# A graph layer and a routed feed-forward layer on one core: 768 instead of 640 target nodes by counting

**Profiler page.** One profiled execution on the slowest core, in us unless ns is written; L12 is line 12 of the kernel. 1 busy time (PEld: TensorE's weight loads), 2 busy tenths in 40 slices (PEclk: granted clock), 3 DMA queues, 4 the chain that ended last, 5 costly groups with the idle time before them and its releaser, 6 DMA issues.

```text
span 833.5 us, 8769 instructions
## 1 busy us (share of the span) xinstructions
PE 714.2 (86%) x2829; PEld 412.1 (49%) x2829; DVE 406.9 (49%) x1303; ACT 307.7 (37%) x596; POOL 465.3 (56%) x850
## 2 busy tenths in 40 slices
PE   3989987798888899887968999999996399969986
PEld 1666762243544454443523565655652147437655
DVE  6659679978476546541134150342432115204375
ACT  1433449857364544520313324332230032222511
POOL 5000007777677667677776776666777677666000
PEclk9989998999999999998989999999997589979999
DMA  9211122132333333354333333233333333333004
GB/s 263 73 50 52 51 88 74 54 91 81 94 94 88 91 89 95 89 190 147 92 89 92 88 92 91 86 91 96 88 95 91 93 92 89 91 95 89 1 1 154
DMA packets 40994, 76.07 MB, mean 91 GB/s; under 512 B 8991, under 2 KB 26416, under 8 KB 40944
## 3 DMA queue, kind: packets, MB, share of 16 engines
q0 software_dynamic: 20832, 56.91, 23.7%
q1 hardware_dynamic: 19296, 17.77, 6.5%
q10 hardware_dynamic: 816, 0.79, 0.4%
HBM read 65.69 MB, written 9.75 MB: 91 GB/s over the span
## 4 chain that ended last, share of the span: by engine, by line
PE 39%; POOL 37%; issue 14%; DMA 6%; DVE 3%; ACT 1%; SPq 0%; DVEq 0%; POOLq 0%
POOL ring L866 36%; PE BIG L1096 13%; PE SM L1167 7%; PE BIG L1055 5%; DMA ring<-message_table,rowT 5%; PE AG L1260 4%; PE SM L1066 3%; PE AG L1066 2%; PE BIG L1036 2%; POOL pause_out L858 1%; PE SM L1142 1%; PE BIG L1083 1%; DMA X<-in_x 1%; DVE oh_key L1491 0%; DVE ve L1328 0%
## 5 line engine op out<-in xcount | busy, mean ns | idle before, releaser
L866 POOL DMA_INDIRECT ring<-message_table,rowT x434 | 441.9, 1018 | 252.6 <-issue 125.5
L1260 PE MATMUL AG<-ring,onehot 128*128 128x512 f16 x594 | 155.9, 405 | 64.0 <-DMA ring<-message_table,rowT 64.0
L1563 DVE TENSOR_SCALAR oh_key<-iota,lists 128x500 f16<-128x500 f16 (+4 forms) x359 | 107.9, 350 | 65.9 <-PE BIG L1230 64.7
L1260 PEld LDWEIGHTS AG<-ring,onehot 128*128 128x128 f16 x594 | 66.1, 117 | 142.2 <-DMA ring<-message_table,rowT 79.6
L1230 PE MATMUL BIG<-oh_key,oh_row 128*128 128x500 f16 (+4 forms) x359 | 100.4, 374 | 22.5 <-DVE oh_key L1563 11.1
L1605 DVE TENSOR_TENSOR onehot<-dst,iota_b 128x512 f16<-128x512 f16 (+3 forms) x163 | 63.0, 419 | 88.6 <-PE AG L1260 88.0
L1167 PE MATMUL SM<-half_b,late 128*128 128x256 f32 x400 | 93.7, 382 | 0.6 <-ACT late L1006 0.6
L1167 PEld LDWEIGHTS SM<-half_b,late 128*128 128x128 f32 x400 | 74.4, 190 | 18.0 <-issue 5.7
L1096 PE MATMUL BIG<-fT,half_a 128*128 128x512 f32 (+1 forms) x192 | 80.9, 576 | 0.8 <-issue 0.8
L1096 PE MATMUL BIG<-half_b,half_a 128*128 128x512 f32 (+2 forms) x200 | 73.0, 521 | 0.5 <-ACT half_b L976 0.5
L1230 PEld LDWEIGHTS BIG<-oh_key,oh_row 128*128 128x128 f16 x359 | 30.1, 99 | 75.2 <-DVE oh_key L1563 37.7
(11 more groups left out here) (178 smaller groups left out, 735.9 us busy)
## 6 DMA issues: line engine op xcount, KB each, us to landing
ring<-message_table,rowT POOLq DMA_INDIRECT x434, 2.8
message_table<-late SPq DMA_DIRECT2D x10, 512.0 KB, 3.7
out<-X SPq DMA_DIRECT2D x24, 128.0 KB
X<-in_x SPq DMA_DIRECT2D x4, 512.0 KB, 6.0
half_a<-in_f SPq DMA_DIRECT2D x1, 1024.0 KB, 7.8
half_b<-in_f SPq DMA_DIRECT2D x1, 1024.0 KB, 5.7
message_table<-late SPq DMA_DIRECT2D x2, 384.0 KB, 2.9
half_a<-in_w_ih_t SPq DMA_DIRECT2D x1, 768.0 KB, 4.3
```

What stands on the lines that cost most here:

```text
L866: nc.gpsimd.indirect_dma_start(ring[:, to * W:(to + 1) * W], None, table, bass.IndirectOffsetOnAxis(ap=rowT[:, t:t + 1], axis=0)).then_inc ...
L1260: mm = nc.tensor.matmul(AG[b % 2][:, :], hot[:, :, i], ring[:, to:to + W], start=(c == FIRST_OF[b] and i == lo), stop=(c == LAST_OF[b] and ...
L1563: nc.vector.tensor_scalar(oh_key[:, t % KR * 512:t % KR * 512 + k * A], iota16[:, 0:k * A], keyT[:, t:t + 1], None, ALU.is_equal).then_inc ...
```

**Old kernel.**

- median of 3 runs: 837.37 us (831.51 to 839.04)
- the profiled execution: 835.29 us, span 833.5 us
- PE busy: 714.2 us, 86% of the span
- POOL busy: 465.3 us, 56%
- DVE / ACT busy: 406.9 us / 307.7 us
- chain that ended last: PE 39%, POOL 37%, issue 14%, DMA 6%
- counting and gathering side by side: about 125 to 385 us
- gathering beside the dense layers: to about 768 us

**Computes.**

```python
n = layernorm(x)
S = n[src]                                   # one row per edge
msgs = where(rel == r, relu(relu(S @ W[r].T + b[r]) @ W[r].T + b[r]), ...)   # r = 0, 1
agg = segment_sum(msgs, dst, 3125)           # sum of messages per target node
gates = agg @ W_ih.T + b_ih + b_hh           # i, f, g, o
hn = sigmoid(o) * tanh(sigmoid(i) * tanh(g))
x = x + (relu(relu(hn @ W1.T + b1) @ W2.T + b2) @ W3.T + b3)
m = layernorm(x)
w = m @ wr + br                              # one weight per node
y = (gelu(m @ w1 + b1) @ w2 + b2) * w        # kept for the 1561 nodes of highest w
x = x + m + where(selected, y, 0)
```

**Change tried.** HOT goes from 5 to 6 and NK from 8 to 10. The constants that follow from these two by the formulas of the file: counted tiles 359 to 393, windows 105 to 139 (windows of one tile 3 to 37), slots 1024 to 1280, dense matmuls 400 to 500, gathered tiles 434 to 400 (COLD 348 to 382), quads 109 to 100, pauses 27 to 24, chunks 163 to 152, chunk matmuls 594 to 549, 0/1 matrices of `choose` 11 to 15. The two blocks 4 and 5 get their sums in `fifth`, side by side in one bank (4 matmuls before, 9 after); `aggT 0` needs slot blocks 0 to 5 instead of 0 to 6. Sums of slot blocks 8 and 9 lie in `agg_ring` until then. The 0/1 matrices lie partly in `oh_row`, the window lows in another place. Where more than two windows would begin within four tiles (ten such places), PE's bank wait is split: for the windows of the next two tiles at t % 4 == 1, and for those of the two after at t % 4 == 3. AB, RING0, RQ and the planner's costs stay.

```diff
-    HOT = 5
+    HOT = 6
-    NK = 8
+    NK = 10
...
-        if hi > RING0 * P:
-            CHOSEN[1, k] = (max(lo, RING0 * P), hi)
+        for o in range(HOT - RING0):
+            if lo < (RING0 + o + 1) * P and hi > (RING0 + o) * P:
+                CHOSEN[1 + o, k] = ((RING0 + o) * P, (RING0 + o + 1) * P)
...
-        win_low = half_a[:, 2 * TW + 384 + NK * P:2 * TW + 384 + NK * P + TH]
+        win_low = half_b[:, 2048 + TW:2048 + TW + TH]
...
-            return more_sums[:, k - 4, :] if k < 7 else agg_ring[:, 0, :]
+            return agg_ring[:, NK - 1 - k, :] if k >= NK - (HOT - RING0) else more_sums[:, k - 4, :]
...
-                    nc.scalar.activation(agg(HOT - 1), big("fifth", s)[:, 0:D], ACT.Copy).then_inc(big_free, 1)
+                    nc.scalar.activation(agg_ring[:, 0:HOT - RING0, :].rearrange("p t d -> p (t d)"), big("fifth", s)[:, 0:(HOT - RING0) * D], ACT.Copy).then_inc(big_free, 1)
...
+                    for o in range(HOT - RING0):
+                        mine = [k for k in range(NK) if (1 + o, k) in CHOSEN]
+                        for k in mine:
+                            last = nc.tensor.matmul(b[:, o * D:(o + 1) * D], chosen[1 + o, k], slot_sums(k), start=(k == mine[0]),
+                                                    stop=(k == mine[-1]), skip_group_check=True)
...
+            def starting(t, m):
+                return [n for n in range(NWIN) if t < WINS[n][0] <= t + m]
...
-                    ahead = [n for n in range(j, NWIN) if t < WINS[n][0] <= t + 4]
+                    ahead = starting(t, 4)
+                    if len(ahead) > 2:
+                        ahead = starting(t, 2)
                     if ahead:
                         pe.wait_ge(big_free, at[("big", "window", ahead[-1])] - 3)
                 elif t + 1 < TH:
                     q = (t + 1) // 4
+                    if len(starting(t - 2, 4)) > 2 and starting(t, 2):
+                        pe.wait_ge(big_free, at[("big", "window", starting(t, 2)[-1])] - 3)
                     pe.wait_ge(rows_by_dve if by_dve(q) else rows_by_act, q // 2 + 1)
```

More of the change, by code:

```diff
@@ L174, in build @@
             CHOSEN[0, k] = (lo, min(hi, RING0 * P))
-        if hi > RING0 * P:
-            CHOSEN[1, k] = (max(lo, RING0 * P), hi)
-    assert HOT == RING0 + 1 and RING0 * P <= 512
+        for o in range(HOT - RING0):
+            if lo < (RING0 + o + 1) * P and hi > (RING0 + o) * P:
+                CHOSEN[1 + o, k] = ((RING0 + o) * P, (RING0 + o + 1) * P)
+    assert RING0 < HOT <= RING0 + 2 and RING0 * P <= 512
     CHUNKS = sorted((q, b) for b in range(HOT, NB) for q in range((first_tile(b) - COLD) // 4, (end_tile(b) - 1 - COLD) // 4 + 1))
@@ L242, in build @@
         span_t = half_a[:, 2 * TW:2 * TW + TH]
-        slot_row = half_a[:, 2 * TW + 384:2 * TW + 384 + NK * P]
-        win_low = half_a[:, 2 * TW + 384 + NK * P:2 * TW + 384 + NK * P + TH]
-        assert TH <= 384 and 2 * TW + 384 + NK * P + TH <= KC * 3 * D + KC * H
+        slot_row = half_a[:, 2 * TW + TH:2 * TW + TH + NK * P]
+        win_low = half_b[:, 2048 + TW:2048 + TW + TH]
+        assert 2 * TW + TH + NK * P <= KC * 3 * D + KC * H and 2048 + TW + TH <= HC * D + KC * 512 + 4 * D
         ring = sb("ring", [P, RQ * 4 * W], F16)
@@ L278, in agg @@
             return agg_ring[:, (b - RING0) % AB, :]
-        more_sums = sb("more_sums", [P, 3, D])
+        more_sums = sb("more_sums", [P, NK - 4 - (HOT - RING0), D])
         def slot_sums(k):
@@ L284, in slot_sums @@
                 return fT[:, :, :].rearrange("p c n -> p (c n)")[:, k * D:(k + 1) * D]
-            return more_sums[:, k - 4, :] if k < 7 else agg_ring[:, 0, :]
-        chosen, used = {}, 0
+            return agg_ring[:, NK - 1 - k, :] if k >= NK - (HOT - RING0) else more_sums[:, k - 4, :]
+        chosen, used = {}, [0, 0]
         for (o, k), (lo, hi) in CHOSEN.items():
-            chosen[o, k] = oh_key[:, used:used + 2 * (hi - lo)].bitcast(F32)
-            used += 2 * (hi - lo)
-        assert used <= KR * 512
+            n = 1 if o and used[1] < RR * 4 * P else 0
+            home = (oh_key, oh_row)[n]
+            chosen[o, k] = home[:, used[n]:used[n] + 2 * (hi - lo)].bitcast(F32)
+            used[n] += 2 * (hi - lo)
+        assert used[0] <= KR * 512 and used[1] <= RR * 4 * P
         def feat(t):
@@ L1113, in phase @@
                 elif kind == "fifth":
-                    mine = [k for k in range(NK) if (1, k) in CHOSEN]
                     b = big("fifth", s)
-                    for k in mine:
-                        last = nc.tensor.matmul(b[:, 0:D], chosen[1, k], slot_sums(k), start=(k == mine[0]), stop=(k == mine[-1]))
+                    for o in range(HOT - RING0):
[3 more added lines that the diff above has]
+                                                    stop=(k == mine[-1]), skip_group_check=True)
                     last.then_inc(big_full, 1)
@@ L1585, in choose @@
                 for (o, k), (lo, hi) in CHOSEN.items():
-                    last = nc.vector.tensor_scalar(chosen[o, k], iota16[:, lo - 4 * P * o:hi - 4 * P * o], slot_node[:, k:k + 1],
-                                                   float(-4 * P * o), ALU.subtract, ALU.is_equal)
+                    last = nc.vector.tensor_scalar(chosen[o, k], iota16[:, lo if not o else 0:hi if not o else P],
+                                                   slot_node[:, k:k + 1], float(-P * (RING0 + o - 1) if o else 0), ALU.subtract,
+                                                   ALU.is_equal)
                 last.then_inc(chosen_ready, 1)
```

**Effect.** Run time went down by 1.0%.

The changed kernel takes 829.2 us (median of 20 runs) against 837.34 us (20 runs): ratio 0.9897, 95% interval 0.9875 to 0.9919. That is 1.0% faster. The forecast was 843 us, 0.7% slower; its faster rival said 807 to 820. The ratio leaves out six executions of the changed kernel that were over 1.5% above its fastest one; the medians are of all 20.

What follows compares the result with a forecast made beforehand. Bounds: PE in supers 1 to 3, then POOL from 631 us. Gather 48 us shorter, less 16 at block 12 and some 40 at the ring; counting 43 longer, PE's waits about as long; span +7; forecast 843 us, range 812 to 858.

Steps and rivals of the forecast that it cites:

- faster rival: PE's visits come early enough that the gather ring doesn't hold POOL; PE the only bound: 807 to 820 us, chance 0.25.
- Counting end: End of PE's last dense piece: 43 us later than before, at 428 us, between 417 and 433.
- aggT 1: Start of this PE step behind super 0, all visits stopped until then: at 485 us.
- POOL standing at block 12: Ring full while quad 48 stays open: POOL stands from 469 us until 485, 16 us.
- Supers 1 to 3: After aggT 1 PE is the bound: 154 + 3 us, ending at 642 with quad 69 just passed; aggT 4 at 680.
- POOL standing for the full ring: In supers 1 to 3 POOL can't start quad v + 8 before PE passes v: some 40 us lost.
- Bank waits: In one-tile windows of the counting, waits for evictions are absorbed; the slower rival said 865 to 870 us, chance 0.10.
- clock full: In the one-tile stretch the clock stays full; the rival had it fall, end at 865 us, chance 0.03.
- Work added to PE: In the counting, more dense and count matmuls, fewer chunk matmuls: PE gains 16 to 19 us of work in all.
- The step that failed: In supers 1 to 3 a visit is placed when the quad five ahead has landed; 22 quads of chunks by their end.
- the cost of the closed block: At block 12, whose last chunk must wait for aggT 1: POOL's 16 us counted as lost from the gather.
- the 48 us: POOL's gather: 34 tiles and 3 pauses less make it 48 us shorter at the steady burst's pace.

Runs made afterwards that it cites:

- Experiment 1: Changed kernel, its planner kept from placing a chunk merely because it has landed while the next dense-layer step has a known time: 844.94 us, ratio 1.0125.
- Experiments 5 and 9: Ring of block sums eleven deep, not eight: on the changed kernel 824.4 us; with measured dense-layer costs and landing times 815.72 us; with all costs measured 804.29 us.
- experiment 6: Changed kernel with measured dense-layer costs in the planner and its first landing moved from 120.5 to 146: 801.33 us, ratio 0.9595.
- experiment 7, b_cold_land: Kernel before the change, with measured dense-layer costs in the planner and its first landing at 146: 844.06 us, ratio 1.0096.
- b_true: Kernel before the change, with all planner costs (dense layers, count and chunk matmuls, dense pieces) and the first landing as measured: 845.31 us, ratio 1.0106.

**Why the prediction was wrong, point by point.**

**Right: most of the mechanism, and of its places.** Counting end 428, measured 430.4. aggT 1 485, measured 486.4, with visits stopped until then. POOL standing at block 12 16 us, measured 17.9. Supers 1 to 3 bound by PE, POOL standing for the full ring in them. Bank waits small in the one-tile stretch (1.3 us), clock full. Work added to PE 16 to 19 us: PE's busy time rose by 730.3 - 714.2 = 16.1 us.

**The step that failed** is one sentence of "Supers 1 to 3": that the planner "places a visit when the quad five ahead has landed". That is the first rule only. Behind the counting the last rule is at work: while the next dense-layer step is not due, any chunk that has landed goes. By the order as built, supers 1 to 3 hold 143 chunk matmuls ahead of the run before aggT 4, not 121, and PE has then passed quad 72, not 69; 127 of the 143 were placed by that last rule. POOL is three quads further on with it, and its standing in the supers is 18.7 us instead of some 40. PE pays 22 matmuls (4.7 us) for it, and the three supers took 163.6 us, not 157, and the run started at 650, not 642; but behind the run PE waited 2.3 us, not some 25. aggT 4 came at 664.5, not 680, and the end moved with it: 827.5, not 841. Experiment 1 puts nearly the assumed order on the chip and gets 844.94 us and 56.8 us of standing: with that sentence true, the sign and the ring's wait would have been right. That it would then have been within 2 us is partly luck, as aggT 4 would have been 6 us too late and the rest 7 us too short. The kernel before showed the rule: in its order all 149 chunk matmuls of supers 1 to 3 were placed by it, between gates, W1, W2, W3 and n2T, where the planner's steps were not yet due.

**Mis-sized: the cost of the closed block.** I booked its 16 us as lost. Experiments 5 and 9 show that opening it brings back at most some 5 us: PE then waits 13 to 19 us for rows that the planner thinks are there.

**The faster rival** had the right sign and too large a size: the ring did hold POOL, only less.

**Where the 48 us went.** The gather is shorter by 34 tiles, and with the old planner 36.6 us of it turn into standing for PE. PE's counting ends 45.6 us later; 19.1 us in it are waits for rows that the planner expects 26 us too early (before the change 15.7). With both put right (experiment 6) the last gather comes 47 us earlier than before the change and the kernel is 4% faster; the same planner without the change is 1% slower (experiment 7). So the work taken off the gather is worth its price; the old order of PE gave some three quarters of it back.

**What to carry to other kernels.**

When an order is written by a planner, read from the instructions themselves where the steps stand; one rule of the planner, applied alone, gave a place three quads off, and with it the wrong sign. A change that moves work between two nearly balanced engines should be judged after the planner's costs and landing times have been set to the measured ones: here the same change was worth 1% with the old ones and 5% with the new, or 4% when each kernel has the best order found for it. A stall that can be seen need not cost its length: POOL's 17.9 us at block 12 shielded PE from waits about as long.

**What the runs showed of the hardware that I had not expected.**

The gather can get longer though POOL hardly waits for PE. In b_true POOL stood 1.8 us for PE, yet its last issue came 10.7 us later than in the kernel before; line 866 was busy 8.3 us longer (450.2 against 441.9). In b_cold_land the last issue came 7.6 us later; there POOL also stood 6.6 us for PE, against 2.7, and line 866 was busy 4.6 us longer. The issues are longer early on: in 125 to 205 us POOL made 43 in the kernel before, 40 in b_cold_land and 36 in b_true; DVE was busy 71.8, 73.4 and 73.6 of those 80 us. This is line 866 alone in the kernel before, in b_cold_land and in b_true (stretch; us, POOL busy (count); granted clock, DMA share, GB/s):

```profile
125.00:165.00 40.00, 28.92 (x17) 0.91 0.22 67
165.00:205.00 40.00, 30.17 (x26) 1.00 0.28 81
```

```profile
125.00:165.00 40.00, 33.27 (x16) 0.91 0.19 57
165.00:205.00 40.00, 27.74 (x24) 0.96 0.27 77
```

```profile
125.00:165.00 40.00, 31.56 (x16) 0.91 0.20 60
165.00:205.00 40.00, 27.84 (x20) 1.00 0.23 67
```

Single issues took up to 3.9 us in both (3.2 before), with a median of 0.95. The Trainium skill, "SBUF — State Buffer", section "SBUF: two separate sides", says that a DVE operation in a two-port mode locks POOL out, so that it can't write the descriptors of its DMAs until DVE lets go. The traces agree in part. The long issues lie where DVE is never idle: seven of 2.25 to 2.46 us in the kernel before from 134.3 to 153.1 us, where DVE is busy 18.8 of 18.8 us. But from 156 to 161 us DVE is busy 5.00 of 5.00 us with the same masks, and three issues there took 0.94 to 0.95 us; so a DVE that is never idle is not enough. Eight key masks of 500 columns took DVE 2.15 us beside the long issues and 2.45 us beside those short ones. No run here changed DVE's masks alone, so the cause is not shown.
